# Folding the key weights with a block-matrix product on TensorE, splitting VectorE's fold of the query weights, and taking the value product first

**Profile.** One profiled execution on the slowest core, in us unless ns is written; L12 is line 12 of the kernel. 1 busy time (PEld: TensorE's weight loads), 2 busy tenths in 40 slices (PEclk: granted clock), 3 DMA queues, 4 the chain that ended last, 5 costly groups with the idle time before them and its releaser, 6 DMA issues.

```text
span 736.8 us, 10464 instructions
## 1 busy us (share of the span) xinstructions
PE 665.6 (90%) x3620; PEld 321.6 (44%) x3620; DVE 317.4 (43%) x841; ACT 175.2 (24%) x344; POOL 147.1 (20%) x130
## 2 busy tenths in 40 slices
PE   6777999999998785999999999999999999999872
PEld 2234555444445443444444544444444544454320
DVE  2886588888886766121311321322212122131210
ACT  1113423423523314112212121122112122122110
POOL 1103203203202201111121121122112112121111
PEclk9998999999998899899999999999999999999996
DMA  8951362121023505799999999999999999999982
GB/s 290 333 212 53 106 224 68 28 65 43 27 100 106 185 18 176 236 366 357 347 337 354 359 358 361 351 346 373 350 322 340 370 345 342 354 357 354 349 229 29
DMA packets 43018, 182.73 MB, mean 248 GB/s; under 512 B 5467, under 2 KB 5595, under 8 KB 38243
## 3 DMA queue, kind: packets, MB, share of 16 engines
q1 hardware_dynamic: 34531, 161.99, 60.8%
q0 software_dynamic: 8448, 20.21, 12.0%
HBM read 167.24 MB, written 14.94 MB: 247 GB/s over the span
## 4 chain that ended last, share of the span: by engine, by line
PE 71%; DVE 10%; DMA 8%; issue 5%; ACT 3%; SPq 1%; POOL 1%; DVEq 0%; POOLq 0%; ACTq 0%
PE bank L1572 19%; PE bank L1302 13%; PE bank L1608 10%; PE bank L1442 10%; PE bank L1458 5%; DMA out<-work,list_out 5%; PE bank L1594 3%; PE bank L1322 3%; DMA wmem<-in_wq_t 2%; PE bank L1580 2%; PE bank L1297 2%; PE bank L1559 1%; DMA out<-work 1%; DVE work L1048 1%; DVE work L951 1%
## 5 line engine op out<-in xcount | busy, mean ns | idle before, releaser
L1302 PE MATMUL bank<-wmem,work 128*120 128x512 f32 x256 | 117.3, 615 | 7.0 <-DVE wmem L979 3.2
L1572 PE MATMUL bank<-ring,work 128*64 128x352 f32 x704 | 111.4, 469 | 6.6 <-DMA ring<-in_w_up 3.6
L1253 DVE COPY work<-bank 128x256 f32<-128x256 f32 x32 | 13.6, 424 | 221.5 <-PE bank L1580 221.5
L603 POOL DMA_INDIRECT out<-work,list_out x32 | 50.7, 1586 | 288.1 <-PE bank L1559 93.2
L1572 PEld LDWEIGHTS bank<-ring,work 128*64 128x64 f32 x704 | 53.2, 139 | 66.2 <-issue 51.0
L1442 PE MATMUL bank<-wmem,work 128*120 128x352 f32 x256 | 80.7, 468 | 0.0
L1302 PEld LDWEIGHTS bank<-wmem,work 128*120 128x120 f32 x256 | 47.3, 190 | 67.6 <-issue 60.1
L1608 PE MATMUL bank<-ring,work 128*64 128x512 f32 (+1 forms) x264 | 63.3, 614 | 5.0 <-DVE work L1254 3.8
L553 POOL TENSOR_TENSOR work<-work,seen 120x480 f32<-120x480 f32 x32 | 38.2, 1228 | 144.2 <-ACT work L690 144.2
L809 ACT COPY work<-bank 128x512 f32<-128x512 f32 x32 | 18.7, 585 | 167.4 <-PE bank L1608 167.4
L1442 PEld LDWEIGHTS bank<-wmem,work 128*120 128x120 f32 x256 | 46.6, 187 | 26.3 <-issue 2.2
(11 more groups left out here) (150 smaller groups left out, 754.6 us busy)
## 6 DMA issues: line engine op xcount, KB each, us to landing
ring<-in_w_gate SPq DMA_DIRECT2D x22, 1408.0 KB, 9.4
ring<-in_w_up SPq DMA_DIRECT2D x22, 1408.0 KB, 10.3
ring<-in_w_down SPq DMA_DIRECT2D x22, 1024.0 KB, 12.2
H<-in_w_gate SPq DMA_DIRECT2D x10, 1408.0 KB, 9.3
H<-in_w_up SPq DMA_DIRECT2D x10, 1408.0 KB, 10.0
wmem<-in_w_down SPq DMA_DIRECT2D x10, 1024.0 KB, 12.2
ring<-in_w_rest SPq DMA_DIRECT2D x22, 384.0 KB, 10.0
work<-in_x SPq DMA_DIRECT2D x8, 480.0 KB, 10.5
```

The costliest lines, as they stand in the source:

```text
L603: nc.gpsimd.indirect_dma_start(out=out, out_offset=bass.IndirectOffsetOnAxis(ap=list_out[:, q:q + 1], axis=0), in_=ys[q], in_offset=None, ...
L1302: ins = pe.matmul(b[0:TILE, 0:cols], of[:, c, :], w[:, c, :], start=(c == 0), stop=(c == n - 1))
L1572: ins = pe.matmul(bank[b][CAP * h:CAP * h + CAP, 0:I], xgT[i][:, c, CAP * h:CAP * h + CAP], w[:, h, c, :], start=(c == 0), stop=(c == KH - 1))
```

**Starting point.**

| what | value |
|---|---|
| median of three runs | 742.31 us |
| the three runs | 742.31, 747.29, 742.22 us |
| the profiled execution | 738.69 us |
| its span in the trace | 736.8 us |
| its mean granted clock of TensorE | 0.967 of full speed |

**Task.**

```python
def _feature_map(x, gamma, beta):
    return _layer_norm(x * gamma + beta)      # over the 32 numbers of one head
...
q = (hidden_states @ Wq.T).reshape(b, t, H, D)      # H = 16 heads, D = 32, width 512
k = (hidden_states @ Wk.T).reshape(b, t, H, D)
v = (hidden_states @ Wv.T).reshape(b, t, H, D)
q = _feature_map(q, gamma, beta)
k = _feature_map(k, gamma, beta)
```

**Patch.**

- Wk now comes in untransposed (`wk_n`), four rows of 512 numbers to a partition block (`wk_rows`), into a part of `ring1` that is free at this time. A 128x128 matrix `fold` is made beside it: POOL fills it with -1/32 in 32x32 blocks on the diagonal and with zero elsewhere, DVE adds the identity and multiplies each row by gamma, which four small transfers of 32 numbers each have brought in as a column (`gam_col`).
- PE multiplies `wk_rows` by `fold` in 16 matmuls 128x128, four into each of the banks 0, 5, 6 and 7, placed between `tokens(1)` and `tokens(2)`. The stationary operand of each takes every fourth number of a row. This gives the transposed and folded Wk at once. ACT copies the four banks to `wk`, ahead of its square root for `a_stats(0)`. DVE's three steps on `wk` are gone.
- Of the fold of `wq`, DVE does the first step where it stood and the other two only after `a_stats(0)`.
- Of tile 0, v is multiplied first, then q, then k.
- SP issues the four gamma columns, the rows of tile 1 and Wk ahead of the columns of tile 2.

```diff
         def build(nc, ..., wq_t, wk_n, wv_t, ...)
+        fold = ring1[:, fold_at:fold_at + P]
+        gam_col = ring1[:, fold_at + P:fold_at + P + 1]
+        wk_rows = ring1[:, fold_at + 2 * P:fold_at + 2 * P + KH * HID].rearrange("p (b k) -> p b k", b=KH)
+        fold_bank = [bank[0], bank[5], bank[6], bank[7]]
...
+            for j in range(P // D):
+                sp.dma_start(gam_col[D * j:D * j + D, :], gamma.rearrange("(d a) -> d a", a=1)).then_inc(fold_in, 16)
+            sp.dma_start(x_first[1][0:TILE], tile_rows(x, 1, KI)).then_inc(x_first_in[1], 16)
+            sp.dma_start(wk_rows, wk_n.rearrange("(b p) k -> p b k", p=P)).then_inc(w_qk_in[1], 16)
             done(sp, x_first_scaled, 0)
             sp.dma_start(xT, columns_of_x(2)).then_inc(xT_in, 16)
-            sp.dma_start(x_first[1][0:TILE], tile_rows(x, 1, KI)).then_inc(x_first_in[1], 16)
-            sp.dma_start(wk, wk_t.rearrange("(p c) n -> p c n", p=P)).then_inc(w_qk_in[1], 16)
             sp.dma_start(wv, wv_t.rearrange("(p c) n -> p c n", p=P)).then_inc(w_v_in, 16)
...
+            done(sp, fold_mm, KH - 1)
             load_pair(sp, 1, 1)
...
+            blocks = fold.rearrange("p (b d) -> p b d", d=D)
+            nc.gpsimd.memset(fold, -1.0 / D).then_inc(fold_ok, 1)
+            pool.wait_ge(fold_ok, 1)
+            nc.gpsimd.affine_select(out=blocks, ...).then_inc(fold_ok, 1)
+            pool.wait_ge(fold_ok, 2)
+            nc.gpsimd.affine_select(out=blocks, ...).then_inc(fold_ok, 1)
...
             root(1, h_mv, h_sd, 0, eps_tok)
+            for c in range(KH):
+                done(act_, fold_mm, c)
+                nc.scalar.copy(wk[:, c, :], fold_bank[c][:, :]).then_inc(fold_ev, 1)
             root(2, a_mv, a_sd, 0, eps)
...
-                done(v, qkv_mm, 2 if isinstance(t, int) and t == 0 and b else 3 * t + b)
+                done(v, qkv_mm, b + 1 if isinstance(t, int) and t == 0 else 3 * t + b)
...
-            heads_folded(0, (0, 1, 2))
+            v.wait_ge(fold_ok, 3)
+            nc.vector.tensor_tensor(fold, fold, ident[:, :], ALU.add).then_inc(fold_ok, 1)
+            v.wait_ge(fold_in, 16 * (P // D))
+            v.wait_ge(fold_ok, 4)
+            nc.vector.tensor_scalar(fold, fold, gam_col[:, 0:1], None, ALU.mult).then_inc(fold_ok, 1)
+            heads_folded(0, (0,))
             rows_folded()
...
             a_stats(0)
+            heads_folded(0, (1, 2))
             beta_centred()
...
-            heads_folded(1, (0, 1, 2))
             with_beta(0, 0)
...
             tokens(1, (2, KI))
+            pe.wait_ge(fold_ok, 5)
+            pe.wait_ge(w_qk_in[1], 16)
+            for c in range(KH):
+                for b in range(KH):
+                    ins = pe.matmul(fold_bank[c][:, b * P:(b + 1) * P],
+                                    wk_rows.rearrange("p b (q c) -> p b c q", c=KH)[:, b, c, :], fold,
+                                    start=True, stop=True, skip_group_check=True)
+                ins.then_inc(fold_mm, 1)
             tokens(2, (0, 4))
             a_columns(0)
             done(pe, w_fold, 1)
+            done(pe, a_ev, 0)
+            done(pe, fold_ev, KH - 1)
+            qkv(0, (2,))
             qkv(0, (0,))
-            qkv(0, (2,))
             qkv(0, (1,))
```

More of the change, by code:

```diff
@@ L36, with build @@
 BANK = 512
-def build(nc, x, x_cols, w_tok, b_tok, gb1, g2, b2, wq_t, wk_t, wv_t, wo_t, gamma, beta, gate_t,
+def build(nc, x, x_cols, w_tok, b_tok, gb1, g2, b2, wq_t, wk_n, wv_t, wo_t, gamma, beta, gate_t,
           w_gate, w_up, w_down, w_rest, sw_gate, sw_up, sw_down, out):
@@ L170, in build @@
                     ring1[:, 0:KI * TILE].rearrange("p (c q) -> p c q", c=KI)]
+        fold_at = KI * (2 * TILE + EXTRA)
+        fold = ring1[:, fold_at:fold_at + P]
+        gam_col = ring1[:, fold_at + P:fold_at + P + 1]
+        wk_rows = ring1[:, fold_at + 2 * P:fold_at + 2 * P + KH * HID].rearrange("p (b k) -> p b k", b=KH)
+        fold_bank = [bank[0], bank[5], bank[6], bank[7]]
+        assert fold_at + 2 * P + KH * HID <= RING - 2 * HID
         b2r = carve(0, HID)
@@ L252, in build @@
         x_scaled = sem("x_scaled")
+        fold_in = sem("fold_in")
+        fold_ok = sem("fold_ok")
+        fold_mm = sem("fold_mm")
+        fold_ev = sem("fold_ev")
         x_first_scaled = sem("x_first_scaled")
@@ L554, in mask_scores @@
                                             ALU.mult).then_inc(s_ok, 1)
+            blocks = fold.rearrange("p (b d) -> p b d", d=D)
+            nc.gpsimd.memset(fold, -1.0 / D).then_inc(fold_ok, 1)
+            pool.wait_ge(fold_ok, 1)
+            nc.gpsimd.affine_select(out=blocks, in_=blocks, compare_op=ALU.is_ge, fill=0.0, base=0,
+                                    pattern=[[-D, P // D], [0, D]], channel_multiplier=1).then_inc(fold_ok, 1)
+            pool.wait_ge(fold_ok, 2)
+            nc.gpsimd.affine_select(out=blocks, in_=blocks, compare_op=ALU.is_ge, fill=0.0, base=D - 1,
+                                    pattern=[[D, P // D], [0, D]], channel_multiplier=-1).then_inc(fold_ok, 1)
             def columns_scaled(t):
@@ L1370, in qkv @@
                     if isinstance(t, int) and t == 0:
-                        if b < 2:
-                            pe.wait_ge(qk_fold[b], 3)
+                        if b == 0:
+                            pe.wait_ge(qk_fold[0], 3)
+                        elif b == 1:
+                            done(pe, fold_ev, KH - 1)
                         else:
@@ L1644, in _ @@
             joined(ROUND - 1, EPAIRS - 1)
-_INS = ['x', 'x_cols', 'w_tok', 'b_tok', 'gb1', 'g2', 'b2', 'wq_t', 'wk_t', 'wv_t', 'wo_t', 'gamma', 'beta', 'gate_t',
+_INS = ['x', 'x_cols', 'w_tok', 'b_tok', 'gb1', 'g2', 'b2', 'wq_t', 'wk_n', 'wv_t', 'wo_t', 'gamma', 'beta', 'gate_t',
         'w_gate', 'w_up', 'w_down', 'w_rest', 'sw_gate', 'sw_up', 'sw_down']
@@ L1664, in layout @@
         'g2': a['L0_tok_g2'].reshape(1, -1), 'b2': a['L0_tok_b2'].reshape(1, -1),
-        'wq_t': a['L0_attn_Wq'].T, 'wk_t': a['L0_attn_Wk'].T, 'wv_t': a['L0_attn_Wv'].T, 'wo_t': a['L0_attn_Wo'].T.reshape(4, 4, -1, a['L0_attn_Wo'].shape[0]).transpose(1, 0, 2, 3).reshape(a['L0_attn_Wo'].T.shape),
+        'wq_t': a['L0_attn_Wq'].T, 'wk_n': a['L0_attn_Wk'], 'wv_t': a['L0_attn_Wv'].T, 'wo_t': a['L0_attn_Wo'].T.reshape(4, 4, -1, a['L0_attn_Wo'].shape[0]).transpose(1, 0, 2, 3).reshape(a['L0_attn_Wo'].T.shape),
         'gamma': a['L0_attn_gamma'], 'beta': a['L0_attn_beta'], 'gate_t': a['L0_ffn_gate_w'].T,
```

**Forecast.** TensorE, busy nine tenths of the span, was taken as the bound, so only its start-up waits could be won: the 742.31 us median less 3.1 (keys at 48.56 against 51.66) gave 739.2 us, range 735.4 to 742.8.

**After the run.** The kernel needs nearly the same time, 0.46% less.

The changed kernel takes 736.97 us (median of 18 runs, 731.83 to 742.21) beside 741.47 us for the kernel before (18 runs). The ratio is 0.9954 with a 95% interval of 0.9931 to 0.9976, so 3.4 us less, between 1.8 and 5.1; the two medians as they stand lie 4.50 us apart, inside that interval. The forecast was 3.1 us less and 739.2 us.

The account below looks back on a forecast made before the run.

Parts of the forecast that it names:

- The gain at the mark: Start-up: the mark, where DVE takes up tile 0's keys, comes at 48.56 us against 51.66, 3.1 us sooner.
- the gain is carried to the end: From tile 0's keys to the program's end: the start-up's 3.1 us stays won, unless the clock changes it.
- PE's track sets v: Tile 0's v waits for PE's new product and half of tokens(2), beginning at 37.7 us; DVE alone would allow 35.4.
- The new product: Fold of Wk on PE: 32 records of 0.217 us, 6.95 us in all, ending at 32.9.
- The first rival: New product on PE: strided weights cost nothing, 3.3 us; gain 5.4 us, time 736.9; chance 0.32.
- The second rival: New product on PE: strided loads don't overlap, up to 0.416 us a record; 745.6 us at that end; chance 0.10.
- The gamma columns: Four small transfers behind bet take 0.8 us, landing at 21.0; first step on wq begins at 21.3, not 18.24.
- DVE's track: DVE's way from gamma columns through the first step on wq to a_n at 34.0; would let v begin at 35.4.
- ACT's cover: Start-up on ACT: despite four copies, a_n is ready 0.8 us before the half of tokens(2) ends.
- v first: Tile 0's products: v ahead of q gives the late fold of wq 1.9 us of cover.
- the third rival: Wk's load lands late, at 29.0 us, eating the 3.1 us gain; with one clock loss 744.1 us; chance 0.05.

Follow-up runs that it names:

- the reordering alone: Kernel before, with the last two steps on wq behind a_stats(0) and v ahead of q, Wk still folded on DVE: ratio 0.9977 (0.9941 to 1.0013).

**Why the prediction was right, and where it was off.**

- **The gain at the mark** was put at 3.1 us and is 2.71. The mark missed its 48.56 by 0.39: the product began 0.19 later than forecast and took 0.39 more, and what follows was 0.19 shorter. That the gain is carried to the end held: 3.15 and 2.76 at the experts in the two pairs of profiles, 6.91 for 7.15 with the product doubled, all with the scatter of 2 us and more on that way; the timed runs, with 1.8 to 5.1, agree. That 739.2 stands above the measured 736.97 is in part the 742.31 it was taken from, the median of three runs, where 18 have 741.47.
- **PE's track sets v.** It held: early gamma columns did not move v, and a second product did, one for one. v began at 38.18 against 37.7.
- **The new product** was put at 6.95 us, 0.217 a record, by the ratio of the two ACT rows; it took 7.34, 0.229. The first rival (no cost of the stride) fell with 0.229 against 0.112 for weights side by side, a ratio of 2.05 where the two ACT rows have 2.1. That a ratio of ACT would hold for TensorE was an assumption; it came out, and no run shows why the two engines should pay alike, so its closeness is in part luck. The rule of the Trainium skill (SBUF — State Buffer, section "Door 1: The DMA port swizzle") that f32 numbers a line of 16 bytes apart don't get full speed agrees with this. The Trainium skill (TensorE: Matmul & The Clock Gate, section "LDWEIGHTS (loading the stationary operand)") puts a load at its columns over 1.2 GHz, which makes 0.107 us for 128, an estimate from its figure; the 0.112 of the contiguous record agrees with it, the 0.229 of the strided one does not. The second rival (no overlap, 0.416) fell too.
- **The gamma columns** were the least well sized step of DVE's track: 0.8 us were put behind `bet` for the four, and they needed 1.2 (`bet` landed at 20.54, DVE went on at 21.76). The first step on `wq` came at 21.97 against 21.3. Since this track had slack, it cost nothing here, but it is what sets v once the product is shorter.
- **ACT's cover** was put at 0.8 us and is 0.8 (`a_n` at 36.26, transposes at 37.07). **v first** was to give the fold of `wq` 1.9 us of cover; the fold ended 2.3 us before q needed it, and q first cost 0.98.
- **Wk late**, the third rival, did not happen in the two profiles of the changed kernel (starts at 26.13 and 26.03), but did in one with early gamma columns.
- What the working missed is what idle time costs a shorter product. In the changed kernel PE has no wait of more than 0.69 us between 21 and 52 us, and the granted clock is 1.00 from the new product to 54.4. With the side by side weights alone, one profile waited 2.17 us and gave back 2.45 us in clock, the other waited 1.08 us and got 5.1 of the first rival's 5.4 us. Against the kernel before, though, the kept clock brought nothing at the mark: there PE lost about 1.7 us in one profile and 1.5 us in the other, in different rows, and the mark stood at 51.66 and 51.56, since k waited for DVE's fold of `wk` in both. The rows of the second profile, beside the earlier trace rows:

```profile
28.80 3.66 PE L1322 MATMUL bank<-wmem,work 128*120 128x512 f32 x8 [2.84 <-DVE H L913]
36.16 0.63 PE L1297 MATMUL bank<-ident,work 120*128 120x120 f32 x4 [3.70 <-ACT work L665]
37.48 8.57 PE L1302 MATMUL bank<-wmem,work 128*120 128x512 f32 x16 [0.69 <-issue]
```

- Which part brought it: as built, neither alone. The split without the product gives 1.2 us at the mark, the product without the split loses 1.7, with a first step on `wq` 3.95 us later than in the kernel before and 1.6 us lost in clock. Whether the product with early gamma columns needs the split at all is not shown; the estimate above says that it does not.

**What to carry to other kernels.**

Where an operand of TensorE is read every fourth f32 number, this case prices the load at twice the contiguous one; look first whether the layout in memory can be changed. Here that took the product from 7.3 to 3.6 us and the kernel's ratio from 0.9954 to 0.9902, with intervals that just overlap. When a chain of small operations on one engine holds the others, putting only what is needed in front can bring part of the gain by itself, 1.2 of 2.7 us here; before crediting it with more, take away the wait that it may only be hiding, here the one for the gamma columns. An idle time of 2 us on TensorE can cost as much again in clock, so judge a shorter stage by what PE does in the time that is won; but lost clock counts only where the products it stretches are what the next step waits for.

**What was not expected of the hardware.**

The clock fell after some idle times and not after others of the same size. After 2.17, 2.43, 3.10 and 3.70 us of waiting q, k and v ran slower (12.98, 12.13 and, for two products, 9.30 and 8.57 us); after 1.08 and 2.08 us they did not. In the kernel before it fell after 2.95 us and not after 3.25 us, in its second profile not after 2.84 us. In the first run with early gamma columns it fell after only 1.33 us, and late: it was 1.00 until 29.70, when PE had been at the new product again since 27.77, and then went to the lower of its two levels (us, busy by engine, PEclk, DMA share, GB/s):

```profile
30.70:32.00 1.30, 1.30 (x7) 1.30 (x7) 1.15 (x2) 0.12 (x1) 0.28 (x1) 0.50 1.09 254
```

The strided product hardly noticed: 7.55 us from its first record to `tokens(2)`, where it takes 7.34 at full clock.

The same kernel's way from the mark to the experts differs by 2 us between two executions, so a single profile shows a gain of 3 us only in the stage where it arises.

When POOL's scaling of the columns and a DVE instruction with two tensor operands outside the banks lie beside each other, the one that begins second is stretched. In the run with the reordering alone, POOL and DVE (timeline, same columns as above):

```profile
22.14 1.79 POOL L561 TENSOR_TENSOR work<-work,gb 128x960 f32<-128x960 f32 x1 [18.20 <-DMA work<-in_x_cols]
```

```profile
22.34 2.13 DVE L904 SCALAR_TENSOR_TENSOR H<-H,nb,work 120x512 f32<-120x512 f32 x1
...
37.03 0.75 DVE L904 SCALAR_TENSOR_TENSOR H<-H,nb,work 120x512 f32<-120x512 f32 x1
```

The same instruction takes 2.13 us beside POOL's scaling and 0.75 without it, and the whole chain to `a_n` is 1.4 us later for it. In the run with all three steps in front it is the other way round, DVE first and then POOL, which takes 3.81 us instead of 1.79:

```profile
26.83 2.29 DVE L1004 SCALAR_TENSOR_TENSOR wmem<-work,wmem 128x2048 f32<-128x2048 f32 x1
```

```profile
26.96 3.81 POOL L583 TENSOR_TENSOR work<-work,gb 128x960 f32<-128x960 f32 x1 [22.07 <-DMA work<-in_x_cols]
```

In the kernel before, the last step on `wq` begins at 22.89, 0.75 us before POOL's scaling ends, and takes 2.90 us where the same step on `wk` takes 2.29. In the changed kernel POOL's scaling starts at 26.38, when the first instruction is done, beside one (L938) that has an operand in a bank; there POOL takes 1.80 us and DVE 0.75. All this is read from rows that lie beside each other in time; no run moves POOL's scaling alone.
